# Four of ten columns of one sort field made by ScalarE instead of VectorE

**Trace summary.** One profiled execution on the slowest core, in us unless ns is written; L12 is line 12 of the kernel. 1 busy time (PEld: TensorE's weight loads), 2 busy tenths in 40 slices (PEclk: granted clock), 3 DMA queues, 4 the chain that ended last, 5 costly groups with the idle time before them and its releaser, 6 DMA issues. The chain is left out here.

```text
span 3052.4 us, 48976 instructions
## 1 busy us (share of the span) xinstructions
PE 2332.0 (76%) x16450; PEld 1796.2 (59%) x16450; DVE 2157.3 (71%) x4448; ACT 1582.3 (52%) x4526; POOL 1967.1 (64%) x2003
## 2 busy tenths in 40 slices
PE   1787699989888899966677888888865677777771
PEld 1677698879887799843344444444434555555551
DVE  9999989988986799832244887888877344343437
ACT  0464467656765676633333555455539455555544
POOL 2000177777777777777773777777756477777772
PEclk7999899989998899955568999999987778777885
DMA  2001011111114322222254777777760233333352
GB/s 64 1 1 44 11 50 50 50 50 50 50 50 47 54 50 50 57 54 52 53 64 119 209 211 205 205 209 211 207 126 19 87 107 106 106 106 106 106 96 56
DMA packets 114891, 270.64 MB, mean 89 GB/s; under 512 B 34543, under 2 KB 51670, under 8 KB 114646
## 3 DMA queue, kind: packets, MB, share of 16 engines
q0 software_dynamic: 89088, 245.53, 32.7%
q1 hardware_dynamic: 25558, 21.98, 2.2%
HBM read 250.96 MB, written 16.42 MB: 88 GB/s over the span
## 5 line engine op out<-in xcount | busy, mean ns | idle before, releaser
L389 POOL DMA_INDIRECT rows_near<-table_a,s_idx_S x464 | 486.4, 1048 | 227.4 <-issue 111.5
L1040 DVE TENSOR_TENSOR work<-work,bank 128x129 f32 (+2 forms) x928 | 390.2, 420 | 288.7 <-PE bank L726 195.1
L389 POOL DMA_INDIRECT rows_near<-table,s_idx_S x464 | 450.0, 970 | 173.4 <-issue 124.3
L389 POOL DMA_INDIRECT rows_near<-table_b,s_idx_D x464 | 465.7, 1004 | 141.4 <-issue 115.2
L389 POOL DMA_INDIRECT given<-table,s_idx_S x464 | 447.2, 964 | 141.3 <-issue 125.2
L726 PE MATMUL bank<-rows_near,oh 128*128 128x129 f32 x1856 | 376.4, 339 | 154.5 <-ACT rows_near L498 122.4
L712 PE MATMUL bank<-scratch 128*128 128x224 bf16 (+1 forms) x2520 | 395.6, 267 | 100.3 <-DVE scratch L1015 78.0
L842 PE MATMUL bank<-scratch,oh 128*128 128x512 f32 x928 | 438.5, 617 | 21.5 <-DVE scratch L1201 21.4
L712 PE MATMUL bank<-rows_near,sort_ring 128*128 128x224 bf16 (+1 forms) x2520 | 395.4, 267 | 50.1 <-DVE sort_ring L1015 29.7
L726 PEld LDWEIGHTS bank<-rows_near,oh 128*128 128x128 f32 x1856 | 291.8, 226 | 226.6 <-ACT rows_near L498 160.8
L581 ACT ACTIVATE e_att<-lrelu 128x32 f32<-128x32 f32 (+1 forms) x232 | 50.4, 217 | 606.9 <-DVE lrelu L1190 606.9
(11 more groups left out here) (201 smaller groups left out, 4410.4 us busy)
## 6 DMA issues: line engine op xcount, KB each, us to landing
rows_near<-table_a,s_idx_S POOLq DMA_INDIRECT x464, 2.6
rows_near<-table_b,s_idx_D POOLq DMA_INDIRECT x464, 2.6
rows_near<-table,s_idx_S POOLq DMA_INDIRECT x464, 3.6
given<-table,s_idx_S POOLq DMA_INDIRECT x464
table<-scratch SPq DMA_DIRECT2D x25, 260.0 KB, 2.1
table<-scratch SPq DMA_DIRECT2D x25, 128.5 KB, 2.9
xs<-in_x SPq DMA_DIRECT2D x1, 3072.0 KB
out_x<-scratch SPq DMA_DIRECT2D x24, 128.0 KB, 1.7
```

What stands on the lines that cost most here:

```text
L389: nc.gpsimd.indirect_dma_start(out=to, out_offset=None, in_=table[:, :], in_offset=bass.IndirectOffsetOnAxis(ap=s_idx[order][:, c:c + 1], ...
L1040: v.tensor_add(a, a, psum).then_inc(sum_free[o], 1)
```

**Timings so far.**

- time, median of 3: 3050.62 us (3050.2 to 3058.38)
- the profiled execution's own time: 3054.22 us
- its span: 3052.4 us
- VectorE busy: 2157.3 us (71%)
- ScalarE busy: 1582.3 us (52%)
- GpSimd busy: 1967.1 us (64%)
- TensorE busy: 2332.0 us (76%)
- range 1 alone: until about 366 us of the span
- first-layer gathers: from about 366 to about 1613 us

**Reference program.**

```python
row, col = (edge_index[0], edge_index[1])
msg_fwd = w * x[col, :c_half]
x_fwd = jax.ops.segment_sum(msg_fwd, row, num_segments=n)
...
msg_bwd = w * x[row, c_half:]
x_bwd = jax.ops.segment_sum(msg_bwd, col, num_segments=n)
...
h = jnp.maximum(_layernorm(x, axis=-1), 0.0)
x = x + _L0_gnn_ref(h, edge_weight, edge_index)
h = jnp.maximum(_layernorm(x, axis=-1), 0.0)
x = x + _L1_gnn_ref(h, ...)      # graph attention, 8 heads, then an output layer
```

**Patch.** In all four ranges ScalarE makes the first four of a batch's ten columns of the field with half the row number (`oh_i1`), with one scaling per column as it does for `oh_i2`; VectorE's multiply covers the last six. [...]

```diff
+ACT_COLS = 4
...
+        half_f = {"S": given[:, 2, :], "D": given[:, 1, :]}
...
             def index_fields(o, n):
                 pool.wait_ge(bits_made, n)
                 g.tensor_copy(half_index[o], both(bits[0]))
+                g.tensor_copy(half_f[o], bits[0])
...
                     last = nc.scalar.activation(oh_i2[n % RING][:, j, :], oh_lane[n % RING][:, j, :], ACT.Copy,
                                                 scale=odd_and_lo[o][:, c:c + 1])
+                    if j < ACT_COLS:
+                        last = nc.scalar.activation(oh_i1[n % RING][:, j, :], oh_lane[n % RING][:, j, :], ACT.Copy,
+                                                    scale=half_f[o][:, c:c + 1])
                 last.then_inc(fields_ready, 1)
...
-                def along(a, w):
-                    return a[:, cols, :].unsqueeze(2).to_broadcast([P, BATCH, w // 2, 2])
+                def along(a, w, skip=0):
+                    return a[:, b * BATCH + skip:(b + 1) * BATCH, :].unsqueeze(2).to_broadcast([P, BATCH - skip, w // 2, 2])
...
-                v.tensor_tensor(two(oh_i1[slot]), two(oh_lane[slot]), along(half_index[o], P), ALU.mult).then_inc(col_ready, 1)
+                skip = ACT_COLS
+                v.tensor_tensor(two(oh_i1[slot][:, skip:, :]), two(oh_lane[slot][:, skip:, :]), along(half_index[o], P, skip),
+                                ALU.mult).then_inc(col_ready, 1)
```

More of the change, by code:

```diff
@@ L996, in place_batch @@
                 n, width = part * BATCHES + b, CUT[h + 1] - CUT[h]
-                slot, cols = n % RING, slice(b * BATCH, (b + 1) * BATCH)
+                slot = n % RING
                 def two(a):
                     return a.rearrange("p j (c two) -> p j c two", two=2)
-                def along(a, w):
-                    return a[:, cols, :].unsqueeze(2).to_broadcast([P, BATCH, w // 2, 2])
+                def along(a, w, skip=0):
+                    return a[:, b * BATCH + skip:(b + 1) * BATCH, :].unsqueeze(2).to_broadcast([P, BATCH - skip, w // 2, 2])
                 def across(a, w):
```

**Effect.** Change in run time: -1.1%.

The kernel took 3015.01 us (median of 4 runs, 3013.14 to 3023.26) against 3050.41 us before (median of 4, 3048.81 to 3058.38): a ratio of 0.9888, 95% interval 0.9875 to 0.9901, so 1.1% faster, and 35.4 us where 14 were forecast.

What follows compares the result with a forecast made beforehand. VectorE was taken to bound the first chunk range and GpSimd's gathers the other three. 3050.6 us less 11 (first range) and 3 (shorter gathers) gave 3036.5 us, range 3029 to 3046.

Steps and rivals of the forecast that it cites:

- The first range: Before any gather, VectorE bounds the kernel; a multiply 0.27 us shorter in 42 batches gains 11 us.
- ScalarE's new work: Four scalings, 1.2 us per batch; beside the gathers ScalarE rises from 123 to about 153 of 190 us, absorbed by waits.
- The feared slip of the sums behind the row buffers: TensorE waits for ScalarE's fields, gathers stall 0.3 us in each of 126 batches, about 3075 us; chance of slower 0.05.
- The other three ranges: GpSimd's gathers bound the kernel there, fetching a row every 1.35 us or so, whatever VectorE does.
- VectorE's 34 us: Multiply work removed beside the gathers, 34 us, from an engine GpSimd doesn't wait for, so off the path.
- the last term: Gathers take 1048 and 1057 ns beside the sort, 958 after; 5% less sort work may give back about 3 us.

**Why the prediction was right in direction and wrong in size.**

Main cause of the outcome: 35.4 us were gained (3050.41 to 3015.01 us), about 11 us because VectorE finishes the first chunk range sooner, and about 25 us because the gathers beside the other three ranges themselves got shorter. A gather (GpSimd's fetch of 128 rows by their numbers) that starts while VectorE multiplies two operands from SBUF is held until that instruction ends. The shorter fourth multiply of a batch and VectorE's step from batch to batch, which it shortens from 6.21 to 5.96 us, together cut these holds, and the gathers took 931.0 instead of 952.1 us. With one operand of every such multiply read from PSUM (lane numbers in place of the weight parts), at an unchanged step of 6.20 us, no gather was held in the 126 batches of the three ranges and the kernel took 3005.56 instead of 3053.77 us.

- **The first range: right.** It was said that VectorE bounds it and that 42 multiplies shorter by 0.27 us give 11 us. The multiply fell from 0.81 to 0.55 us, the first gather came 12.1 us earlier, and with the change in this range alone the kernel took 3043.11 instead of 3053.77 us.
- **ScalarE's new work: right.** It was to grow to about 153 us in a stretch of 190 us and to be taken up by its waits for rows. It measured 151.8 us, and those waits fell from 63.4 to 28.1 us. The feared slip of the sums behind the row buffers didn't come: no wait in front of a gather beside the sort is longer than 0.3 us.
- **The other three ranges: the step that failed.** It was said that gathers set the pace there, that VectorE's 34 us are taken from an engine GpSimd doesn't wait for, and that the longer gathers beside the sort give back 5% of their excess, about 3 us. There is indeed no semaphore wait, but the conclusion that a row is fetched every 1.35 us whatever VectorE does was wrong, and so was the size of the last term, by a factor of eight: with the change in these ranges alone the kernel took 3027.97 instead of 3053.77 us. The excess was scaled by VectorE's share of time, but it is made of holds that last to the end of one instruction. Before, 124 of 126 batches held two gathers; after, 60 did, and the holds of the second of the two fell from 28.0 to 13.7 us in sum.
- **The rest of it is VectorE's step, which the prediction didn't weigh.** The holds of a batch's first held gather fell from 45.3 to 37.0 us in sum. With the short multiply kept in the three ranges and 0.26 us of other VectorE work put back, the step was 6.21 us again, the first holds were 57.6 us and the kernel took 3051.96 against 3051.18 us: nothing was left of the gain. With the long multiplies kept and 0.27 us per step removed from another instruction, it took 3035.95 us. So the 25 us come from both together: the short multiply alone gave nothing here, and the short step alone gave 15 us. The traces give a likely reason, which no run tests: where two steps of ordinary length (under 6.5 us) follow each other, nine gathers start in them (41 of 41 times before), and their holds, 1.15 us, are about what two steps (12.41 us) leave beside nine free gathers (11.24 us). With the short multiply at the old step it was 1.14 us in three holds instead of four; with the shorter step as well, 0.71 us.
- **Taken apart and not settled.** The two parts run alone add up to the whole (10.7 + 25.8 and 35.4 us). The profiled executions differ by only 31.0 us; the one after was the slowest of its four runs (3023.26 us), and what made it so stays open. Which part of a gather is held isn't seen in the trace. That it lies near the gather's beginning is argued from two things: a gather that begins 0.08 us before the last multiply ends is free, and so is one that begins 0.32 us before the first multiply starts.

**What to carry to other kernels.**

When an engine is the bottleneck by its instructions' durations, compare the fastest and the mean duration of one shape (here 0.94 and 1.05 us) and look in the order of time at what the other engines run under the slow ones: no semaphore wait need show it. A hold that ends with another engine's instruction is counted by how often and where the two meet, not by busy shares, so a small change of step can give or take many times its proportional share (here 25 us for 3). In this kernel one operand of all four multiplies read from PSUM instead of SBUF took the holds away altogether (880.2 instead of 952.1 us of gathers). With one of the four read from PSUM, at an unchanged step, the gathers still took 947.6 us and the kernel 3050.34 instead of 3053.77 us, so such a change may show little until the last of the holding instructions is gone.

**What the runs showed of the hardware.**

- An indirect gather of 128 rows takes 0.944 us on GpSimd. Under a VectorE multiply of two SBUF operands it lasts up to 0.66 us longer and ends in step with the multiplies, 0.735 us apart; under compares with one PSUM operand of the same 0.8 us it isn't held at all.
- VectorE isn't slowed in turn: the multiply takes 0.817 us beside the gathers and 0.813 us without them.
- GpSimd's gathers and VectorE's multiplies, which no direct wait joins, still fall into step: before, nine gathers started wherever two steps under 6.5 us followed each other (41 of 41 times). A quarter of a microsecond per step changed the sum of all holds from 73 us to 51 us (multiply shortened) or 60 us (other work shortened); with the multiply shortened and the step kept, it was 71 us.
